# Eight weight-residual subtractions moved from VectorE to GpSimd in a quantised residual stack

**Profile.** The page is one execution under the profiler, slowest core; times in us unless marked ns, Lnnn a source line. Parts: engine busy times, 40 slices in busy tenths (PEclk is TensorE's granted clock), DMA queues, the critical chain, the costliest instruction groups (busy, mean ns, idle before and its releaser), DMA issues.

```text
span 500.5 us, 8219 instructions
## 1 busy us (share of the span) xinstructions
PE 478.6 (96%) x3056; PEld 445.0 (89%) x3056; DVE 430.8 (86%) x529; ACT 355.6 (71%) x400; POOL 18.5 (4%) x16
## 2 busy tenths in 40 slices
PE   3979699899989999999999999999999999999997
PEld 3978389898889889998999889998999889998997
DVE  4999999999999999999999989997999979941300
ACT  6989868888778876988598966886598857610110
POOL 2112014100000000000000000000000000000000
PEclk9989889999999999999999999999999999999999
DMA  8975252920544037402751157102831255110011
GB/s 285 416 282 156 93 177 92 393 69 1 215 205 132 1 106 314 131 0 84 268 157 43 60 178 251 60 0 96 319 93 42 84 185 198 42 42 0 0 42 42
DMA packets 18112, 67.00 MB, mean 134 GB/s; under 512 B 2608, under 2 KB 5936, under 8 KB 14000
## 3 DMA queue, kind: packets, MB, share of 16 engines
q1 hardware_dynamic: 18096, 66.81, 38.4%
HBM read 56.84 MB, written 9.96 MB: 133 GB/s over the span
## 4 chain that ended last, share of the span: by engine, by line
PE 59%; DVE 28%; issue 6%; ACT 5%; DMA 1%; DVEq 0%; SPq 0%; ACTq 0%
PE x_bank L750 29%; PE out_bank L717 25%; DVE y L520 11%; DVE uq L506 6%; DVE tq L496 4%; PE low_bank L723 3%; ACT tq L349 2%; DVE uq L526 2%; DVE x L531 1%; DVE x2l L592 1%; ACT mask L365 1%; PE out_bank L735 1%; PE out_bank L734 1%; DVE y L506 1%; DMA xin<-x 1%
## 5 line engine op out<-in xcount | busy, mean ns | idle before, releaser
L750 PE MATMUL x_bank<-x,w1b 128*128 128x256 f32 x1024 | 227.0, 384 | 6.6 <-DVE x L531 6.6
L750 PEld LDWEIGHTS x_bank<-x,w1b 128*128 128x128 f32 x1024 | 196.9, 193 | 34.9 <-DVE x L531 7.6
L349 ACT ACTIVATE tq<-xin,magic,rdelta 128x1024 f32<-128x1024 f32 x128 | 157.4, 1232 | 3.6 <-DMA xin<-x 3.6
L365 ACT ACTIVATE mask<-absx,negtop 128x1024 bf16<-128x1024 f32 x112 | 128.1, 1144 | 34.1 <-DVE y L520 32.4
L520 DVE COPY_PREDICATED y<-mask,uq 128x1024 f32<-128x1024 int16 x112 | 151.0, 1348 | 0.1
L717 PE MATMUL out_bank<-x2h,w2h 128*128 128x256 f32 x512 | 144.8, 283 | 0.4 <-ACT outb L411 0.4
L717 PE MATMUL out_bank<-x2h,w2l 128*128 128x256 f32 x512 | 144.8, 283 | 0.0
L717 PE MATMUL out_bank<-x2l,w2h 128*128 128x256 f32 x512 | 144.7, 283 | 0.0
L496 DVE TENSOR_SCALAR tq<-tq,par 128x1024 f32<-128x1024 f32 x128 | 97.0, 758 | 5.3 <-ACT tq L349 3.7
L717 PEld LDWEIGHTS out_bank<-x2h,w2h 128*128 128x128 f32 x512 | 97.9, 191 | 0.6 <-ACT outb L411 0.6
L717 PEld LDWEIGHTS out_bank<-x2l,w2h 128*128 128x128 f32 x512 | 98.1, 192 | 0.0
(11 more groups left out here) (64 smaller groups left out, 283.7 us busy)
## 6 DMA issues: line engine op xcount, KB each, us to landing
w1b<-w SPq DMA_DIRECT2D x32, 1024.0 KB, 4.8
xin<-x SPq DMA_DIRECT2D x16, 512.0 KB, 4.6
out<-outb SPq DMA_DIRECT2D x14, 512.0 KB, 2.9
w1b<-w2n SPq DMA_DIRECT2D x4, 1024.0 KB, 11.7
stage<-w2t SPq DMA_DIRECT2D x8, 512.0 KB, 5.6
ua<-e_dram SPq DMA_DIRECT2D x16, 128.0 KB, 3.8
va<-la SPq DMA_DIRECT2D x8, 128.0 KB, 3.7
ua<-a SPq DMA_DIRECT2D x16, 64.0 KB, 3.8
```

What stands on the lines that cost most here:

```text
L349: nc.scalar.activation(tq[:, s % TQ, :], chunk(xin, c), ACT.Identity, bias=magic[:, 0:1], scale=rdelta[:, g:g + 1]).then_inc(t_ready, 1)
L365: nc.scalar.activation(mask[:, s % MK, :], absx[:, :], ACT.Relu, bias=negtop[:, g:g + 1], scale=1.0).then_inc(mask_ready, 1)
L750: last = nc.tensor.matmul(x2_bank[j][:, (o % 2) * T:(o % 2 + 1) * T], w1b[:, o, k * P:(k + 1) * P], x1[:, k, :], start=(o % 2 == 0 and k = ...
```

**Starting point.**

| what | value |
|---|---|
| median of three runs | 502.29 us (501.82 to 502.66) |
| the profiled execution's own time | 502.29 us |
| its span in the profile | 500.5 us |
| TensorE (PE) busy | 478.6 us, 96% |
| VectorE (DVE) busy | 430.8 us, 86% |
| ScalarE (ACT) busy | 355.6 us, 71% |
| GpSimd (POOL) busy | 18.5 us, 4%, 16 instructions |
| chain that ended last, by engine | PE 59%, DVE 28%, issue 6%, ACT 5%, DMA 1% |
| last long VectorE piece in that chain | starts at 204.83 us, 1.26 us |
| first long TensorE piece behind it | starts at 207.81 us |
| VectorE rescale, L496, 128x1024, mean | 758 ns |
| VectorE clamp, L506, 128x1024, mean | 817 ns |

**Reference program.**

```python
x = x + _L0_cond_ref(x, condB_thresholds, condB_deltas, condB_zeropoints)  # 8 groups, round, clip, select
x = x + _L1_cond_ref(x, L1_cond_weight, itok_B_3_7)      # einsum('bsi,boi->bso', x, weight[ids])
x = x + _L2_cond_ref(x, itok_B_0_2, L2_cond_W, L2_cond_lora_A, L2_cond_lora_B_w)
        # base = einsum('bsi,oi->bso', x, W);  low = x @ lora_A[ids];  delta = low @ lora_B.T * 0.5
x = x + _L3_cond_ref(x, L3_cond_A, L3_cond_B, itok_B_3_7) # (x @ B[ids].T) @ A[ids].T
return x
```

**Modification.** The subtraction that writes each `w2l` tile leaves VectorE's order, at all eight places, and is issued on GpSimd right behind the identity add of the same tile. GpSimd waits there for ScalarE's rounded tile, and signals the same semaphore as VectorE did. In GpSimd's order the clearing of `ua` stands behind the second subtraction, and each identity add behind the subtraction of the tile before.

```diff
@@ block.gpsimd
                 diag = stage[:, o % 2, o * P:(o + 1) * P]
                 nc.gpsimd.tensor_tensor(diag, diag, eye, ALU.add).then_inc(diag_ready, 1)
+                pool.wait_ge(w2h_ready, o + 1)
+                nc.gpsimd.tensor_tensor(w2l[:, o, :], stage[:, o % 2, :], w2h[:, o, :].bitcast(f32),
+                                        ALU.subtract).then_inc(w2l_ready, 1)
                 if o == 1:
                     pool.wait_ge(store_done[0], 16)
                     nc.gpsimd.memset(ua[:, :], 0.0).then_inc(ua_zero, 1)
@@ block.vector
-            def split_w2(s):
-                for o in range(OT):
-                    if s == W2_AT[o] + 1:
-                        dve.wait_ge(w2h_ready, o + 1)
-                        nc.vector.tensor_tensor(w2l[:, o, :], stage[:, o % 2, :], w2h[:, o, :].bitcast(f32),
-                                                ALU.subtract).then_inc(w2l_ready, 1)
-
@@
             for s in range(STEPS):
-                split_w2(s)
                 quantiser(0, s, True)
-            split_w2(STEPS)
             quantiser(1, 0)
@@ def batch
                 for s in range(1, STEPS + 1):
-                    if kind == FIRST:
-                        split_w2(STEPS + s)
                     if s == DVE_V:
```

**Outcome.** The kernel now needs 1.5% more time.

The changed kernel takes 509.84 us, median of four runs (509.17 to 510.21), against 502.44 us before: a ratio of 1.0147, 95% interval 1.0133 to 1.0162. The profiled execution has a span of 508.2 us, 7.7 us more than before.

What follows compares the result with a forecast made beforehand. VectorE was taken to bound the kernel where the change acts. The 502.3 us before, plus 5 us net loss on VectorE and 1 us for later tiles, gave 508 us, range 498 to 517.

Steps and rivals of the forecast that it cites:

- VectorE as the limit: VectorE, busy 33.65 of 34.00 us from 60 to 94 us, sets the pace; time lost there before 206 us reaches the end.
- The border at 206 us: The chain of waits runs mostly through VectorE until 206 us and through TensorE from 207.8 us on.
- The price of one subtraction on GpSimd: Each 1024-column subtraction on GpSimd holds VectorE up by 1.7 to 2.4 us, against 1.12 us removed from VectorE.
- The net loss: VectorE loses 0.6 to 1.3 us eight times, 5 to 10 us less some overlap; 5 us entered the sum.
- The last microsecond: GpSimd delivers tiles later, staging buffers refill later, and ScalarE, taking them in fixed order, may stand: 1 us more.
- The other side: Subtractions slip in beside VectorE, most of 9.0 us is kept, TensorE sets the end near 495 us; faster 0.19.

**Why the prediction was right.**

The change was forecast to make the kernel slower, at 508 us (498 to 517); it took 509.84 us against 502.44 us, a ratio of 1.0147 (1.0133 to 1.0162).

**Main cause.** While GpSimd runs a two-input operation on SBUF, VectorE's rescales, clamps and selects stand until it ends. The eight subtractions of 128x1024 took 9.05 us of VectorE's time before. On GpSimd they lengthened VectorE's other instructions by 15.8 us over the same work, up to one instruction that starts at 98.8 us before and at 106.6 us after (rescales 12.96, clamps 2.54, selects 0.33), 1.98 us for each subtraction. Run by themselves, with nothing waiting for them, eight such subtractions added on GpSimd to the kernel before cost 14.7 us, while the same eight added on VectorE cost 8.8 us. With GpSimd's subtractions cut to 16 columns, its order of waits kept and TensorE's products the same in number and size, the kernel took 495.1 us.

This is what the Trainium skill states in "SBUF — State Buffer", section "Who interferes with whom": VectorE in a two-port mode, or with two inputs from SBUF while GpSimd reads SBUF, and GpSimd take a shared pair of ports by an exclusive lock for a whole instruction, and the one that comes later blocks fully. The traces agree: the rescale that met a GpSimd subtraction and the memset behind it took 3.73 us in place of 0.75, a subtraction on GpSimd took 4.66 us where two such VectorE operations were ahead of it and 2.58 us elsewhere, and the addition that reads PSUM kept its 0.67 us.

**VectorE as the limit.** It was said that VectorE sets the pace up to 206 us and that its time reaches the end one for one. Right: the 7.8 us lost by 107 us in the changed kernel end as 7.7 us in the span, and eight subtractions added on VectorE, 9.0 us by their starts, made the kernel 8.8 us longer. The border at 206 us is not fixed, though: two of these eight started behind it, at 212.9 and 224.6 us, and counted too, as VectorE, itself later, stayed in the chain until 270.6 us.

**The price of one subtraction on GpSimd.** It was taken from a 128-column add that held VectorE up by 0.21 us: eight times that, 1.7 us, to 2.4 us for 1024 columns, the upper figure without working. It measured 1.98 us per subtraction in the changed kernel and 1.84 us alone. The GpSimd instruction itself takes 2.4 to 2.6 us when it doesn't wait; VectorE is spared part of that where its current instruction had started first, or reads PSUM. That a factor of eight came close is partly luck: for eight times the columns the instruction grows from 0.46 us to between five and six times that, and what it holds VectorE up by to about nine times. The net loss was put at 5 to 10 us, and entered the sum at 5; it measured 6.8 us (15.8 - 9.05), which is the larger part of what the forecast fell short by.

An estimate from the Trainium skill, "GPSIMD Engine Reference", section 3.1, would be 2.2 us of GpSimd for 1024 columns, half of its measured 4497 ns for 2048. The traces have 2.39 and 2.58 us for undisturbed ones.

**The last microsecond.** The step that failed is the one on late tiles: ScalarE, waiting for tiles that come later, was to cost 1 us. VectorE's idle time did grow by 1.04 us, but not for that reason. ScalarE waited 4.7 us for GpSimd's adds, and VectorE waited for none of it, since ScalarE works up to four rescales ahead. With each add issued ahead of the subtraction ScalarE's wait fell to 2.3 us and the kernel took 511.1 us, no less. The idle time is a wait of 1.05 us for TensorE's first finished product of batch 0, where there had been one of 0.21 us. The two rows, before and after:

```profile
66.52 0.69 DVE L585 TENSOR_TENSOR x<-x_bank,x 128x512 f32<-128x512 f32 x1 [0.21 <-PE x_bank L750]
```

```profile
71.55 0.69 DVE L588 TENSOR_TENSOR x<-x_bank,x 128x512 f32<-128x512 f32 x1 [1.05 <-PE x_bank L742]
```

VectorE used to run one of its eight subtractions in that interval, so for one of the eight most of the removed time only became waiting. That its size came out at the expected 1 us is luck.

**The other side.** As the way to a faster kernel it was said that the subtractions might slip in beside VectorE, with TensorE then setting the end near 495 us. They don't slip in. The kernel in which they take almost nothing did reach 495.1 us, but TensorE wasn't what held it there: VectorE was in the chain until 199 us (206 us before), and had gained only 6.7 us of the 9.

**What to carry to other kernels.**

Before moving an elementwise operation from VectorE to GpSimd, compare what it takes from VectorE with how long it will hold VectorE up from the other engine: here 1.13 us against nearly 2 us, so the idle engine was the dearer place wherever VectorE was full. The short GpSimd instructions that a trace already has give a first estimate of the price, by how much the VectorE instructions beside them are lengthened: here 1.7 us by the count of columns, where 1.84 to 1.98 us were measured. A chain of waits that runs through the moved work is not proof that its lateness costs anything: look whether the full engine ever stood idle for it.

**What was not expected of the hardware.**

Selects and operations with two SBUF inputs are held up as fully as the rescales: a `copy_predicated` of 1.34 us took 3.58 us, and a `scalar_tensor_tensor` of 1.28 us took 3.23 us. In the changed kernel most of the loss (12.96 of 15.8 us) fell on the rescales, but this hangs on how GpSimd's starts lie in VectorE's order: with the adds issued ahead of the subtractions, two selects took 3.54 and 3.58 us.

The time on GpSimd grows when it is held off, without a bound that its own size gives: a 128x128 add took from 0.46 to 5.59 us in the kernel before, with VectorE going from one instruction to the next. A GpSimd duration in such a stretch is waiting more than work.

A longer wait of TensorE did not go with a lower clock behind it. Batch 0's second chunk started at 60.2 us before, after 3.9 us of idling, and at 65.5 us in the changed kernel, after 8.0 us. Over the first 9 us from its start the granted clock was 0.71 before and 0.74 in the changed kernel.
